# A step's scores ahead of the values in TensorE's program of a fused GroupNorm and attention kernel

## The diff under test

On TensorE alone, `scores(s)` is issued before `values(s - 2)`. `unit_scores(n)` stands ahead of both as it did, in the steps that have one; what follows the two is unchanged. No wait, buffer or instruction is changed, and no other engine's program.

```diff
                 if t % 2 == 0 and in_units(n):
                     unit_scores(n)
+                if in_steps(s):
+                    scores(s)
                 if in_steps(s - 2):
                     values(s - 2)
-                if in_steps(s):
-                    scores(s)
                 late_unit = t % 2 == 0 and in_units(n - TURNED)
```

## What the kernel has to compute

```python
x_norm = group_norm32(x, gamma, beta)            # 32 groups of 16 channels
qkv = jnp.einsum('oc,bchw->bohw', w_qkv, x_norm) + b_qkv[None, :, None, None]
q, k, v = jnp.split(qkv, 3, axis=1)              # each reshaped to (b, H, d, n), H = 8, d = 64, n = 1024
attn = jnp.einsum('bhdn,bhdm->bhnm', q, k) * d ** (-0.5)
attn = jax.nn.softmax(attn, axis=-1)
out = jnp.einsum('bhnm,bhdm->bhdn', attn, v).reshape(b, c, h, w)
proj = jnp.einsum('oc,bchw->bohw', w_proj, out) + b_proj[None, :, None, None]
return x + proj
```

## The kernel as it stood

| what | value |
|---|---|
| time, median of 3 runs | 3374.86 us (3372.62 to 3375.32) |
| the profiled execution: its time, its span | 3370.2 us, 3368.5 us |
| TensorE (PE) busy | 3258.3 us, 97% |
| VectorE (DVE) busy | 2313.1 us, 69% |
| ScalarE (ACT) busy | 2758.7 us, 82% |
| GpSimd (POOL) busy | 2545.6 us, 76% |
| granted TensorE clock, mean | 0.991 |
| chain of waits, by engine | PE 78%, DVE 7%, POOL 6%, ACT 5%, DMA 1% |
| chain of waits, by line | scores 5% (L556) and 5% (L557), flo 4% (L1418), plo 2% (L1411) |
| one scores matmul in the chain (L556 at 1699.66 us, L557 at 1699.88 us) | 0.22 us each |
| plo, one subtraction on GpSimd (L1411) | 1175 ns mean, 1024 times |
| wait of the maxima's matmuls for DVE's reduction (M L539) | 25.0 us, 52 times |

### Profiler output for the unedited kernel

How to read it: one execution, slowest core, us unless ns; L and a number is a source line. 1 busy time by engine, 2 the same in 40 slices (tenths; PEclk the granted TensorE clock), 3 DMA queues, 4 the chain that set the end, 5 groups by cost and what they waited for, 6 DMA issues and landing times.

```text
span 3368.5 us, 101092 instructions
## 1 busy us (share of the span) xinstructions
PE 3258.3 (97%) x40728; PEld 2051.6 (61%) x40728; DVE 2313.1 (69%) x4066; ACT 2758.7 (82%) x4094; POOL 2545.6 (76%) x2235
## 2 busy tenths in 40 slices
PE   2899999999999999999999999999999999999998
PEld 1456666666666666666666666666666666666664
DVE  7666776767667676776767767676776767766664
ACT  4688888888888888888888888888888888888885
POOL 5478777777777777777777777777777777777776
PEclk6999999999999999999999999999999999999999
DMA  3487887888788887887888798788787878788786
GB/s 106 92 149 137 160 160 153 159 156 164 148 165 160 148 169 149 162 154 159 160 151 164 150 162 162 150 166 152 161 158 153 158 156 165 145 155 147 142 155 129
DMA packets 1343506, 512.66 MB, mean 152 GB/s; under 512 B 1242432, under 2 KB 1291584, under 8 KB 1343040
## 3 DMA queue, kind: packets, MB, share of 16 engines
q1 hardware_dynamic: 1343040, 506.19, 78.8%
HBM read 69.74 MB, written 33.55 MB: 31 GB/s over the span
## 4 chain that ended last, share of the span: by engine, by line
PE 78%; DVE 7%; POOL 6%; ACT 5%; issue 2%; SPq 1%; DMA 1%; DVEq 0%; ACTq 0%; POOLq 0%
PE G L497 15%; PE F L576 11%; PE G L527 10%; PE G L625 8%; PE O L582 6%; PE M L539 6%; PE O L584 6%; PE O L583 6%; PE S L556 5%; PE S L557 5%; POOL flo L1418 4%; POOL plo L1411 2%; DVE mx L1068 2%; DVE fmx L1058 1%; ACT f L877 1%
## 5 line engine op out<-in xcount | busy, mean ns | idle before, releaser
L1418 POOL TENSOR_TENSOR flo<-f,fhi 128x512 f16<-128x512 f32 x1024 | 1172.6, 1167 | 447.1 <-ACT f L877 401.5
L1411 POOL TENSOR_TENSOR plo<-p,phi 128x512 f16<-128x512 f32 x1024 | 1201.3, 1175 | 332.9 <-ACT p L866 332.6
L1058 DVE TENSOR_REDUCE fmx<-F 128x1 f32<-128x1024 f32 x512 | 626.2, 1223 | 555.1 <-PE F L576 555.1
L1068 DVE TENSOR_REDUCE mx<-M 128x1 f32<-128x512 f32 x1016 | 697.9, 687 | 365.9 <-PE M L539 364.7
L866 ACT ACTIVATE phi<-S 128x512 f16<-128x512 f32 x1024 | 624.8, 610 | 352.8 <-PE S L557 352.5
L497 PE MATMUL G<-xh,wT 128*128 128x512 f16 x3072 | 759.7, 380 | 6.5 <-DVE xh L1032 6.5
L866 ACT ACTIVATE p<-S 128x512 f32<-128x512 f32 x1024 | 626.4, 612 | 0.0
L875 ACT ACTIVATE fhi<-F,fbias 128x1024 f16<-128x1024 f32 x512 | 573.6, 1120 | 14.6 <-DMA fhiT<-fhi 9.3
L877 ACT ACTIVATE f<-F,fbias 128x1024 f32<-128x1024 f32 x512 | 577.9, 1129 | 0.0
L576 PE MATMUL F<-qk 128*128 128x512 f16 x2048 | 526.2, 379 | 1.8 <-ACT f L877 1.8
L582 PE MATMUL O<-vb,phi 128*128 128x65 f16 x4096 | 477.2, 194 | 7.0 <-POOL plo L1411 6.0
(11 more groups left out here) (133 smaller groups left out, 5476.6 us busy)
## 6 DMA issues: line engine op xcount, KB each, us to landing
xin<-in_x_dram SPq DMA_DIRECT2D x64, 512.0 KB, 4.1
qk<-qkhi SPq DMA_DIRECT2D x256, 128.0 KB, 3.3
qk<-qkhi SPq DMA_DIRECT2D x512, 64.0 KB, 2.1
yb<-in_x_dram SPq DMA_DIRECT2D x60, 512.0 KB, 3.9
out_dram<-yb SPq DMA_DIRECT2D x60, 512.0 KB, 3.0
qk<-qklo SPq DMA_DIRECT2D x128, 128.0 KB, 3.2
qk<-qklo SPq DMA_DIRECT2D x256, 64.0 KB, 2.5
fhiT<-fhi SPq DMA_TRANSPOSE x512, 3.2
```

The lines of the kernel that those rows point to most:

```text
L1058: nc.vector.tensor_reduce(fmx[:, n % 2:n % 2 + 1], F[:, :], AX.X, ALU.max, negate=True).then_inc(f_max, 1)
L1068: nc.vector.reduce_max(mx2[:, t, half:half + 1], bank[:, :], AX.X).then_inc(reduced, 1)
L1411: nc.gpsimd.tensor_tensor(plo[:, s % 2, :], p32[:, s % 2, :], phi[:, s % 2, :], ALU.subtract).then_inc(plo_done, 1)
L1418: lo = nc.gpsimd.tensor_tensor(flo[:, n % 2, cols], f32[:, cols], fhi[:, n % 2, cols], ALU.subtract)
```

## Timing with the edit

Run time stayed within half a per cent, up by 0.32%.

The kernel takes 3384.74 us after the change (median of 8 executions, 3382.28 to 3387.40) against 3374.11 us before (8 executions beside them, 3371.73 to 3376.16): a ratio of 1.0032, 95% interval 1.0022 to 1.0042. It is 10.6 us slower. The profiled executions differ by more, 3385.7 - 3368.5 = 17.2 us of span: that of after is the slowest of its eight (3387.4 us), that of before took 3370.2 us.

The account below looks back on a forecast made before the run. TensorE, busy 97% of the span, was taken to bound the kernel. A gain of 6 us at plo less 3.6 us back at the placed maxima gave roughly -3 us: 3372 us, within 3358 to 3388 us.

Parts of the forecast that it names:

- the scores' wait for the exponentials of the step before: Scores reached 0.36 us earlier: mostly free, as exponentials ended 0.78 us before the values began; visible wait 0.3 us.
- behind the pair of blocks TensorE stands where it stood: On TensorE after the two swapped blocks: position unchanged, as no instruction is removed or added; no cost counted.
- The gain at plo: At the values, reached 0.44 us later: filling their waits for plo with scores gains about 6 us, perhaps 9.
- The cost at the placed maxima: At a pair's first step, scores wait 0.36 us for maxima placed by DMA; some 10 passes, about 3.6 us back.
- The strongest way to the other side: Maxima late in all 64 pairs, ScalarE's other copy holding scores: 23 us lost, 6 gained, 3392 us; slower 0.27.

## Looking back

### Why the prediction was wrong

The prediction was 3372 us, slightly faster, most likely within 0.2%. The kernel came out 10.6 us slower, 3384.74 against 3374.11 us (ratio 1.0032): inside the range of 3358 to 3388 us, but slower where it was to be faster. What TensorE loses ahead of a block is taken below from the distance between the starts of its matmuls, less the time of their columns, summed over 59 of the 64 pairs; the blocks are counted by the step of the program in which TensorE reaches them.

**The main cause: the scores are now asked for before ScalarE's late exponentials are done, and the ready values stand behind them.** The prediction said that the scores' wait for the exponentials of the step before was mostly free, since in one step of the timeline they had ended 0.78 us before the values began, and put it at nothing in its sum. This is the step of it that failed. That slack isn't the same in all steps. Once per image, in step 15 of its second pair, ScalarE makes a copy of x of 1.06 us ahead of the exponentials, and they end when the scores of step 0 are due, at 1833.53 us with the scores at 1833.59 us in the trace of before. The values had filled the time. With the scores first TensorE stands 0.36 us there in nearly every image, and its loss ahead of these scores went from 1.7 to 7.9 us. With that copy cut to 8 columns of 1024 the new order took 3378.14 us and the old one 3373.15 us, so it cost 5.0 us instead of 10.6 us: 5.6 us, about half of the outcome, is this (2 to 9 us by the scatter of the executions). With the new order only at this step and at the step of the placed maxima the kernel was 5.6 us slower, 3377.97 against 3372.38 us. The total of the waits for these exponentials said 0.3 us before, and that figure measured how well the values covered the lateness, not how much lateness there was.

**The second cause was not in the prediction at all: others read what the values write.** It held that behind the pair of blocks TensorE stands where it stood, and looked only at which wait TensorE meets. For VectorE the values end later, and that was a cost put at nothing. VectorE waits for the values that close a group of eight steps, and they now end 0.43 us later. Its waits for them went from 51.2 to 74.6 us. Mostly that is idle time of an engine that has it to spare, but in an image's last pair three small instructions of the statistics follow, and the delay takes the first two out of a gap in GpSimd's work: they went from 268 and 225 ns in the mean to 1129 and 1029 ns. VectorE then comes late to the maxima of the second head's scores, ScalarE, which needs them, to its exponentials (its waits for VectorE's bias went from 4.8 to 18.4 us), and TensorE stands longer ahead of M, the matmuls of the next pair's maxima. With the scores ahead in the step of these values alone (step 3) the kernel took 3366.96 us, and with the old order back in the last pair of each image 3363.36 us, against 3372.38 us before: 3.6 us for this collision; in the traces of the two 3.2 us show ahead of M in step 8.

The Trainium skill's page "SBUF — State Buffer", section "Who interferes with whom", states that a VectorE instruction with two inputs in SBUF contends with a GpSimd instruction that reads SBUF, and that the one that starts second blocks until the first is done. The trace agrees: the three instructions have two SBUF inputs each and ended at 1906.61, 1907.72 and 1908.84 us, GpSimd's three subtractions at about 1906.6, 1907.70 and 1908.82 us. The other side of it shows too: VectorE's bias of a unit (L1060, one column, one tensor read) ran at 1910.01 us, in the middle of a GpSimd subtraction that had begun at 1909.33 us, and took 0.15 us.

**The gain at plo was right.** The values wait for plo, the remainder of the exponentials that GpSimd works out, and the prediction put the worth of filling these waits at 6 to 9 us. In the traces of the full change TensorE's loss ahead of the values fell by some 6.8 us, and with the scores ahead in step 3 alone, but not in an image's last pair, the kernel was 9.0 us faster (ratio 0.9976, 0.9967 to 0.9985).

**The cost at the placed maxima came out near its figure, but not in the way it was worked out.** The prediction put it at 3.6 us: some ten places, from DMA's 1% of the chain, at 0.36 us each. The visible wait went from 1.4 to 5.2 us, and the loss ahead of the scores that need the maxima (step 2) from 1.7 to 5.1 us, but 2.6 us of these 3.4 us are three places where it grew by 0.7 to 1.0 us, more than the 0.36 us by which the scores are asked for sooner. The same places vary from trace to trace: one of the three had 0.5 us before the change and 1.2 to 1.3 us in three kernels that kept the old order there. Over the traces the loss at this step is 1.7 to 2.6 us in five kernels with the old order in it and 3.3 to 5.6 us in three with the new one. So a cost is there, and that 3.6 us met it is partly luck; no run isolates it.

**The strongest way to the other side** was named with both of its parts, ScalarE held up by another copy among them, and sized at 23 us for all 64 pairs less the gain, which gave 3392 us, outside the stated range. The copy matters once in four pairs, not in each. The conditions were named but not looked at in the steps where they could hold.

The parts don't add up to the outcome one by one. A delay of TensorE at step 0 also shortens its later wait for plo (from 3.2 to 0.1 us in the third pair, when only steps 0 and 2 had the new order), and when these two steps got the old order back the wait turned up ahead of the scores of step 1 (4.1 us). What is left besides the two causes, the maxima and the gain is roughly 7 us, by 10.6 - 5.6 - 3.6 - 3.4 + 9.0, of which each term is loose by some microseconds. The traces have it in small changes at M in steps 9, 11 and 13 (4.3 us), at the values of the second head's units (2.8 us), and in the very last pair of heads, where no next pair is left to project: there TensorE stands 0.5 us for the exponentials ahead of seven of the scores, and from that pair's first step to the last matmul the trace is 2.5 us longer. No run isolates these.

### What to carry to other kernels

In a fixed program of a bound engine, the order of two blocks decides which of them covers the wait of the other. Before a swap, look at both waits in every step of the period, above all where the partner does something extra, and take the time at which the partner is done, not the total of waits, since a total near zero can mean that the other block covers it exactly. Then look for the readers of the block that is moved back, and for what follows in their programs. A swap made only where its gain was seen, in step 3 of three pairs in four, gave -9.0 us where the swap everywhere gave +10.6.

### What the runs showed of the hardware

Three VectorE instructions on four columns, with two inputs in SBUF, cost 3.3 us instead of 1.45 us when GpSimd was working without a pause: each took about as long as one GpSimd subtraction (1.16 us) where the first two had taken 0.16 us in GpSimd's gap, and, as each needs the result of the one before, they paid one after the other. VectorE's larger subtractions of the same kind (L1032, 128x512) moved by little: 1250 ns in the mean before, 1285 ns after.
